# Eight-core two-layer transformer block: a new opening order, low halves made by TensorE and ScalarE, and a shorter closing normalization

### Which function is being tuned?

```python
xn = layernorm(x)
x = x + attn_rel(xn) + ffn0(xn)     # layer 0
xn = layernorm(x)
x = x + attn(xn) + ffn1(xn)         # layer 1

def attn_rel(h):                    # q, k, v: h @ W.T + b, by heads
    s = (q @ k.T + einsum('ld,lrd->lr', q, dist_emb[clip(r - l, -64, 8) + 64])) / sqrt(8)
    return softmax(s) @ v @ Wo.T + bo

def ffn0(h):
    n = layernorm(h) * g1 + be1
    y = h + n + (n @ mix_w + mix_b)
    n = layernorm(y) * g2 + be2
    p = softmax(n @ router_w)       # kept where it is among the top 2
    return y + sum_e p_e * (silu(n @ w1[e] + b1[e]) @ w2[e] + b2[e])

def ffn1(h):
    o1 = layernorm(h + attn16(h)) * ln1_g + ln1_b
    return layernorm(o1 + sum_e gate_e * (gelu(o1 @ We1[e] + be1[e]) @ We2[e] + be2[e])) * ln2_g + ln2_b
```

### What does the change do?

- Loads: the five rows come as one partition of 2.5 KB in place of 128 copies, and a product with a column of ones (`widen_rows`) on TensorE with two copies on ScalarE (`take_rows`) makes the 128 copies. The spread pattern is no longer loaded but made by GpSimd from the unit matrix. The column biases move from ScalarE's queue to SyncE's. The value weights are third in ScalarE's queue and were fifth.
- GpSimd makes the root of the second normalization ahead of the copy of the key weights, after two small jobs and `far`.
- Low parts of the first sequence: for three of the four pairs TensorE adds minus the high part onto the projection in PSUM (`minus_k`, `minus_q`), and ScalarE adds the bias and rounds. `q_low.0` and the second sequence stay on VectorE.
- The closing normalization takes its subtraction and gain (`centre_acc`) ahead of the wait for the root, and joins the scaling with the last addition.
- The orders of all five engines are written anew, from first to last; `fill` has 24 products where it had 31 (9 at the start, where it had 10, and fifteen later).

Core of the diff (each "..." leaves lines out):

```diff
     "tensor": """
-        fill.10 turn_x.0 fill.2 q.0 v.0 k.0 turn_n1.0 k.1 q.1 spread.0 spread.1 fill.3 spread.2 fill.1 spread.3 fill.1
-        mix.0 fill.2 scores.0 scores.1 spread.4 scores.2 scores.3 turn_max.0 spread.5 turn_max.1 spread.6 subtract.0
-        subtract.1 spread.7 scores.4 scores.5 turn_x.1 scores.6 scores.7 turn_hid.0 values.0 k.2 turn_max.2 up.0
-        turn_values.0 up.1 subtract.2 logits.0 up.2 turn_max.3 scores.8 v.1 up.3 subtract.3 scores.9 up.4 turn_n1.1
...
+        fill.9 turn_x.0 widen_rows.0 v.0 q.0 q.1 turn_n1.0 k.0 k.1 mix.0 minus_k.0 minus_q.1 minus_k.1 spread.0 spread.1
+        fill.3 turn_x.1 fill.2 spread.2 spread.3 fill.2 k.2 scores.0 scores.1 scores.2 turn_hid.0 scores.3 up.0 logits.0
+        turn_max.0 up.1 turn_max.1 spread.4 subtract.0 up.2 spread.5 subtract.1 scores.4 scores.5 up.3 values.0 scores.6
+        scores.7 turn_values.0 q.2 up.4 down.0 down.1 q.3 down.2 turn_max.2 down.3 turn_max.3 up.5 k.3 subtract.2
+        subtract.3 up.6 down.4 down.5 spread.6 up.7 values.1 spread.7 up.8 turn_values.1 spread.8 scores.8 scores.9
...
+        turn_ao.2 score.12 score.13 o.2 values.13 score.14 turn_values.12 v.4 values.14 turn_values.13 turn_hid.2
+        score.15 turn_values.14 logits.2 up.32 values.15 qk.5 most.16 most.17 up.33 turn_values.15 fill.8 up.34 down.32
+        most.18 most.19 up.35 turn_ao.3 down.33 up.36 most.20 most.21 o.3 down.34 down.35 up.37 most.22 most.23
...
     "scalar": """
-        copy_wq.0 take_x.0 high_q.0 high_k.0 take_n1.0 high_k.1 high_q.1 exp.0 exp.1 take_x.1 take_hid.0 take_values.0
-        high_k.2 hidden.0 tanh.0 hidden.1 exp.2 tanh.1 router_exp.0 hidden.2 tanh.2 hidden.3 exp.3 tanh.3 hidden.4
...
+        copy_wq.0 take_x.0 take_rows.0 high_q.0 high_q.1 take_n1.0 high_k.0 high_k.1 k_low.0 q_low.1 k_low.1 take_x.1
+        high_k.2 take_hid.0 hidden.0 tanh.0 hidden.1 router_exp.0 tanh.1 exp.0 hidden.2 exp.1 tanh.2 hidden.3 tanh.3
+        take_values.0 high_q.2 hidden.4 tanh.4 high_q.3 hidden.5 tanh.5 high_k.3 exp.2 hidden.6 exp.3 tanh.6 hidden.7
...
     "vector": """
-        var_x.0 norm_x.0 var_n1.0 norm_n1.0 bias0.0 take_v.0 q_low.0 k_low.0 var_x.1 mask_spread.0 mask_spread.1
-        mask_spread.2 mask_spread.3 add_mix.0 q_low.1 partial_max.0 partial_max.1 mask_spread.4 partial_max.2
-        minus_max.0 partial_max.3 mask_spread.5 minus_max.1 norm_x.1 mask_spread.6 var_x1.0 mask_spread.7 k_low.1
-        norm_x1.0 partial_max.4 var_n1.1 partial_max.5 partial_max.6 partial_max.7 minus_max.2 k_low.2 norm_n1.1 bias0.1
...
+        var_x.0 norm_x.0 var_n1.0 norm_n1.0 take_v.0 bias0.0 var_x.1 q_low.0 add_mix.0 norm_x.1 mask_spread.0 var_x1.0
+        mask_spread.1 mask_spread.2 mask_spread.3 norm_x1.0 var_n1.1 k_low.2 partial_max.0 partial_max.1 partial_max.2
+        partial_max.3 minus_max.0 take_logits.0 silu.0 minus_max.1 mask_spread.4 silu.1 router.0 mask_spread.5 compare.0
+        silu.2 choose.0 partial_max.4 silu.3 partial_max.5 divide.0 partial_max.6 norm_n1.1 q_low.2 silu.4 add.0
...
+        norm_x1.3 divide.21 divide.22 take_logits.3 divide.23 router.3 compare.3 add.22 choose.3 add.23 var_acc.2
+        centre_acc.2 norm_acc.2 add.24 add.25 add_b2.3 add.26 add.27 add.28 add.29 add.30 add.31 var_acc.3 add_o.5
+        centre_acc.3 norm_acc.3
     "gpsimd": """
-        root.0 copy_wk.0 root.1 far.0 spread_copy.0 gain_n1.0 place.0 mask.0 mask.1 half_b1.0 root.2 mask.2 shift.0
-        shift.1 root.3 root.4 mask.3 shift.2 shift.3 gain_n1.1 shift.4 root.5 shift.5 mask.4 shift.6 clear.2 mask.5
-        shift.7 shift.8 mask.6 shift.9 shift.10 mask.7 shift.11 shift.12 shift.13 root.6 clear.3 shift.14 shift.15
-        root.7 clear.4 root.8 clear.5 gain_hid.2 root.9 gain_hid.3 root.10 root.11
+        root.0 negate.0 spread_copy.0 far.0 root.1 copy_wk.0 gain_n1.0 root.2 mask.0 mask.1 half_b1.0 root.3 root.4
+        mask.2 shift.0 shift.1 mask.3 place.0 shift.2 shift.3 shift.4 mask.4 shift.5 shift.6 clear.2 shift.7 gain_n1.1
+        mask.5 root.5 shift.8 mask.6 shift.9 shift.10 mask.7 shift.11 shift.12 root.6 shift.13 shift.14 clear.3 shift.15
+        root.7 clear.4 root.8 gain_hid.2 clear.5 root.9 gain_hid.3 root.10 root.11
     """,
 }
 
...
-        spread_once = sb("spread_once", [2 * GD, GH * P])
+        rows_once = sb("rows_once", [1, FIRST_ROWS * D])
+        negative = sb("negative", [P, PAIR, P], f32r)
...
             load(sp, x0_loaded, X[:, 0:T, :], x[:, 0:T, :])
             load(sp, wq_loaded, wq_once[:, :, :].rearrange("p g c -> p (g c)"), a["L0_attn_Wq"])
+            load(sp, cols_loaded, cols[:, :], a["cols"])
+            load(sp, rows_loaded, rows_once[:, :], a["rows"][0:FIRST_ROWS].rearrange("(o r) d -> o (r d)", o=1))
             load(sp, mix_loaded, mixw[:, :], a["L0_ffn_mix_w"])
-            load(sp, rows_loaded, rows[:, 0:FIRST_ROWS, :], a["rows"][0:FIRST_ROWS].partition_broadcast(P))
             load(sp, rel_loaded, far[:, :], a["far"])
             load(sp, rel_loaded, toep[:, :], a["toep"])
             load(sp, x1_loaded, X[:, T:, :], x[:, T:, :])
...
             load(act, eye_loaded, eye[:, :], a["eye"])
             load(act, wk_loaded, wk_once[:, :, :].rearrange("p g c -> p (g c)"), a["L0_attn_Wk"])
-            load(act, cols_loaded, cols[:, :], a["cols"])
-            load(act, spread_loaded, spread_once[:, :], a["spread"])
             load(act, wv_loaded, wv[:, 0, :], a["L0_attn_Wv"])
             load(act, const_loaded, const[:, :], a["const"])
...
+            def low_half(bank, pair, parts, bias, lo, less, split, sums):
+
+                act.wait_ge(less.sem, pair + 1 - sums)
+                if pair > 0:
+                    act.wait_ge(split.sem, pair)
+                rows_ = slice(lo, lo + GD)
+                for g in (2 * pair, 2 * pair + 1):
+                    last = act.activation(parts[rows_, 0, g, :], bank[rows_, (g % 2) * L:(g % 2 + 1) * L], ACT.Identity,
+                                          bias=bias[rows_, g:g + 1])
+                last.then_inc(split.sem, 1)
+
...
+                elif what == "k_low":
+                    low_half(projected(0, "k", i), i, ks, bk, 2 * GD, k_less, k_split, 0)
+                elif what == "q_low":
+                    low_half(projected(0, "q", i), i, qs, bq, GD, q_less, q_split, 1)
+                elif what == "take_rows":
+                    act.wait_ge(rows_widened, 1)
+                    act.activation(rows[:, 0:4, :], score[0][:, 512:1024].rearrange("p (r d) -> p r d", r=4), ACT.Copy)
+                    act.activation(rows[:, 4, :], down_bank[:, 0:D], ACT.Copy).then_inc(rows_ready, 1)
...
+            pool.memset(negative[:, :, :].bitcast(f32), 0.0).then_inc(negative_ready, 1)
             pool.wait_ge(zero_ready, 1)
+            pool.wait_ge(negative_ready, 1)
...
                 elif what == "spread_copy":
 
-                    pool.wait_ge(spread_loaded, counts[spread_loaded])
-                    pool.tensor_copy(spread[0:2 * GD, :, :], spread_once[:, :].rearrange("p (h c) -> p h c", h=GH)
-                                     ).then_inc(spread_ready, 1)
-                    pool.wait_ge(spread_ready, 1)
+                    pool.wait_ge(eye_loaded, counts[eye_loaded])
+                    for half_ in range(2):
+                        own = slice(half_ * GD, (half_ + 1) * GD)
+                        pool.tensor_copy(spread[own, :, :].rearrange("p h (r d) -> p h r d", d=HD),
+                                         eye[own, own].rearrange("p (h d) -> p h d", d=HD).unsqueeze(2).broadcast_to(
+                                             (GD, GH, RHO, HD))).then_inc(spread_ready, 1)
+                        pool.wait_ge(spread_ready, half_ + 1)
+                elif what == "negate":
+
+                    pool.wait_ge(eye_loaded, counts[eye_loaded])
+                    for j, own in enumerate((slice(GD, 2 * GD), slice(2 * GD, 3 * GD))):
+                        pool.tensor_scalar(negative[own, j, own], eye[own, own], -1.0, None, ALU.mult).then_inc(negative_ready, 1)
+                        pool.wait_ge(negative_ready, 2 + j)
...
                 for g in (2 * pair, 2 * pair + 1):
                     last = pe.matmul(bank[:, (g % 2) * L:(g % 2 + 1) * L], w[:, g, :], xT[:, SEQUENCE_OF[att], :],
-                                     start=True, stop=True)
+                                     start=g % 2 == 0, stop=True, skip_group_check=True)
                 last.then_inc(done.sem, 1)
+
+            def less_high(bank, which, pair):
+
+                parts, taken, less = ((qs, q_taken, q_less), (ks, k_taken, k_less))[which]
+                pe.wait_ge(negative_ready, 3)
+                pe.wait_ge(taken.sem, taken.at(0, pair + 1))
+                for g in (2 * pair, 2 * pair + 1):
+                    last = pe.matmul(bank[:, (g % 2) * L:(g % 2 + 1) * L], negative[:, which, :], parts[:, 0, g, :],
+                                     start=False, stop=True, skip_group_check=True)
```

(102 more changed lines are left out.)

49 lines of the change are left out of this document (4 added, 45 removed).

### What did one profiled run look like?

How to read it: one execution, slowest core, us unless ns; L and a number is a source line. 1 busy time by engine, 2 the same in 40 slices (tenths; PEclk the granted TensorE clock), 3 DMA queues, 4 the chain that set the end, 5 groups by cost and what they waited for, 6 DMA issues and landing times.

```text
span 280.7 us, 6295 instructions; the slowest of 8 cores (276.3 to 280.7 us)
## 1 busy us (share of the span) xinstructions
PE 257.7 (92%) x2387; PEld 216.9 (77%) x2387; DVE 189.9 (68%) x474; ACT 157.8 (56%) x309; POOL 62.2 (22%) x70
## 2 busy tenths in 40 slices
PE   6478799999999989999999999989999999999991
PEld 4367678898978879868887876777788777989990
DVE  3388998997877668798999963458887114264224
ACT  2140258472742654768427687992335999992530
POOL 6276551341552332051000020400000003000000
PEclk9889799999999999999999999999999999999998
DMA  4889898000000000045100000131300000000000
GB/s 97 251 225 278 150 289 262 2 2 0 1 2 2 0 2 0 2 154 164 60 2 19 2 21 0 77 116 75 112 4 19 21 2 2 2 0 19 4 0 19
DMA packets 13516, 17.27 MB, mean 62 GB/s; under 512 B 2016, under 2 KB 8560, under 8 KB 13488
## 3 DMA queue, kind: packets, MB, share of 16 engines
q1 hardware_dynamic: 12688, 16.50, 20.5%
q10 hardware_dynamic: 800, 0.39, 0.5%
HBM read 14.00 MB, written 2.36 MB: 58 GB/s over the span
## 4 chain that ended last, share of the span: by engine, by line
PE 73%; DVE 10%; DMA 6%; ACT 4%; issue 3%; SPq 1%; POOL 1%; ACTq 1%; DVEq 0%; POOLq 0%
PE up_bank L1065 13%; PE down_bank L1084 10%; PE value_bank L1084 9%; PE score L1065 6%; PE score L916 5%; PE value_bank L983 4%; DMA wv<-in_L_attn_Wv 3%; PE small L848 3%; PE score L1017 3%; PE score L957 3%; PE value_bank L976 3%; PE score L1031 2%; PE score L903 2%; DVE pm L1276 2%; PE small L840 2%
## 5 line engine op out<-in xcount | busy, mean ns | idle before, releaser
L593 ACT ACTIVATE probs<-score 128x1024 f32<-128x1024 f32 x48 | 47.7, 1023 | 17.8 <-PE score L957 13.7
L1065 PE MATMUL up_bank<-hidT,w 128*128 128x256 f32 x176 | 46.9, 389 | 0.8 <-ACT half_up L568 0.4
L1316 DVE TENSOR_REDUCE most<-score 128x4 f32<-128x1024 f32 x32 | 38.1, 1221 | 5.3 <-PE score L1017 3.8
L715 POOL TENSOR_TENSOR rstd<-ve,half 128x2 f32<-128x2 f32 x12 | 8.6, 720 | 148.6 <-DVE ve L1216 148.5
L568 ACT ACTIVATE half_up<-up_bank,half_b 128x256 f32<-128x256 f32 x64 | 26.9, 474 | 24.4 <-PE up_bank L1065 22.1
L1065 PEld LDWEIGHTS up_bank<-hidT,w 128*128 128x128 f32 x176 | 30.2, 190 | 6.3 <-ACT half_up L568 1.8
L1084 PE MATMUL down_bank<-w,hT 128*128 128x128 f32 x256 | 32.9, 277 | 0.0
L1084 PE MATMUL value_bank<-w,hT 128*128 128x128 f32 x256 | 32.8, 277 | 0.0
L1084 PEld LDWEIGHTS down_bank<-w,hT 128*128 128x128 f32 x256 | 31.1, 192 | 1.5 <-issue 0.2
L1084 PEld LDWEIGHTS value_bank<-w,hT 128*128 128x128 f32 x256 | 30.9, 192 | 1.1
L1395 DVE SCALAR_TENSOR_TENSOR hT<-tanh_up,half_up 128x512 f32<-128x512 f32 x32 | 22.4, 705 | 3.7 <-ACT tanh_up L576 2.9
(11 more groups left out here) (174 smaller groups left out, 415.0 us busy)
## 6 DMA issues: line engine op xcount, KB each, us to landing
w<-in_L_ffn_w SPq DMA_DIRECT2D x2, 1024.0 KB, 11.5
w<-in_L_ffn_We SPq DMA_DIRECT2D x2, 1024.0 KB, 12.0
by_head<-halves SPq DMA_DIRECT2D x4, 512.0 KB, 2.9
ks<-by_head SPq DMA_DIRECT2D x12, 128.0 KB, 2.7
qs<-by_head SPq DMA_DIRECT2D x12, 128.0 KB, 2.7
qs<-mostT SPq DMA_DIRECT2D x4, 128.0 KB, 2.6
rows<-in_rows SPq DMA_DIRECT2D x1, 448.0 KB, 6.4
rows<-in_rows SPq DMA_DIRECT2D x1, 320.0 KB, 9.5
```

The costliest lines, as they stand in the source:

```text
L593: act.activation(probs[:, x % KEPT, :], src[:, :], ACT.Exp, scale=SCALE).then_inc(probs_ready.sem, 1)
L1065: last = pe.matmul(hidden_bank(i)[:, (ft % 2) * L:(ft % 2 + 1) * L], w1[:, layer_of(f), e, ft * P:(ft + 1) * P], hidT[:, f % B, :], start= ...
L1316: v.tensor_reduce(most[:, att % 2, :, PAIR * jp:PAIR * jp + PAIR, g].rearrange("p t e -> p e t"), score_of(("most", m)).rearrange("p (e t ...
```

### How fast was the old version?

| what | us |
|---|---|
| median of 3 runs (lowest, highest) | 283.36 (280.56, 283.61) |
| the profiled execution, its own time | 282.46 |
| span of the profile, slowest core | 280.7 |
| spans of the eight cores | 276.3 to 280.7 |
| TensorE matmul busy | 257.7 (92%) |
| VectorE busy | 189.9 (68%) |
| ScalarE busy | 157.8 (56%) |
| GpSimd busy | 62.2 (22%) |

### What happened to the run time?

Change in run time: +0.81%.

Over 20 runs of each, the median went from 282.27 us to 284.71 us; the ratio is 1.0081, with a 95% interval of 1.0056 to 1.0105. The change made the kernel slower by 0.8%, where 1.9% faster was forecast.

What follows compares the result with a forecast made beforehand. The prediction took TensorE to bound the kernel from about 30 to 274 us, with VectorE close behind early. From 283.4 us it took 4.5 us (opening) and 0.9 us (end), giving about 278.0 us, range 273.5 to 282.5 us.

Steps and rivals of the forecast that it cites:

- up to 1 us for seven of them: Idle products on TensorE: seven fewer give up to 1 us, set against the subtracting products and the widening.
- The wait for the value weights would vanish, 3 us: Opening: the value projection's wait for weights landing at 12.21 us nearly vanishes; keys start near 10 us, about 3 us sooner.
- First scores near 17 us: Opening: first scores come at about 17 us instead of 22.46 us, with three splits moved from VectorE to ScalarE.
- An earlier opening lasts (4.5 of 5 us), as TensorE's work is fixed: After the first scores: some 4.5 of 5 us gained lasts, since mostly a fixed amount of TensorE work follows.
- The strongest rival in the prediction: All engines' new orders: TensorE waits mid-span for VectorE or GpSimd; 6 us of waits give 284 us; no separate chance.
- The subtracting products and the widening cost up to 1 us: TensorE's added work: six subtracting products and the widening cost about what seven fewer idle products give, up to 1 us.
- The closing normalization, 0.9 us: End of kernel, behind the root: two short operations of about 0.6 us remain of three, a gain of 0.9 us.

### Why was the prediction wrong?

The forecast was 278.0 us, from an opening shorter by 4.5 us and an end shorter by 0.9 us. Measured: 284.71 us against 282.27 us.

**Main cause of the loss: a late wait with no idle products ahead of it any more.** Near 185 us TensorE waits for copies of the queries of layer 1. The kernel before had groups of idle products (products whose result nobody reads) ahead of this wait; the new order has one group behind it. Cores 4 and 6 then waited 1.64 and 1.88 us, and their TensorE fell to a granted clock of 0.50 from about 186 to 193 us. From the scores behind the wait to the next scores of the same kind they took 9.0 and 8.9 us, the six cores that kept their clock 6.1 us: the drop cost some 2.8 us. They ended last, at 280.5 and 280.7 us. Cores 1 and 5, which had no wait there, ended at 275.1 and 274.9 us; that is not the drop alone, as cores 3 and 7 had no wait either and ended at 277.0 and 278.9 us. As the slowest of eight cores sets the time, a drop on some of them is enough: cores with a mean clock below 0.975 went from 0.05 to 0.63 per run, the slowest core from 280.2 to 282.0 us. With only the kernel before's late idle products put behind the wait the ratio was 1.0078, as much as the whole loss, though there the median core lost too (277.9 to 280.6 us). With the changed kernel's group put ahead of the wait no core fell, and the ratio went from 1.0081 to 1.0034: somewhat more than half of the loss. The prediction counted the idle products as time to be saved (up to 1 us for seven of them) and did not ask what stands behind each group. The Trainium skill (TensorE: Matmul & The Clock Gate, "What's actually happening") says that the array's clock goes by how busy it has been recently; the rows agree in that each drop near 186 us came with a wait. But core 2 waited 1.72 us and kept its clock at 1.00, and in the kernel before one core waited 1.91 us behind its idle products and kept it too, so the length of the wait alone doesn't tell which core falls.

**No gain to set against it.** The forecast took 4.5 us from the opening, and this is the term that failed: the typical core's span went from 277.9 to 277.6 us. Step by step:

- *The wait for the value weights would vanish, 3 us.* It did vanish, but its length was that of one core. The profile of the slowest core showed the value projection at 12.21 us behind a wait of 3.43 us; the other seven cores of that execution waited 0 to 1.64 us and began it between 8.68 and 10.39 us. The median moved from 9.65 to 7.89 us, 1.8 us. A term was read from the core with the longest wait and taken for the kernel's.
- *First scores near 17 us.* Their median went from 19.7 to 24.2 us (the 22.46 us that the forecast started from were the slowest core's). In the new order VectorE takes a second sequence's normalization ahead of masking the spread queries, and that normalization and the addition ahead of it stood still behind GpSimd's masks (rows in the last section); TensorE takes that sequence's turn and key projection ahead of the scores. With the masking put first and these two items put behind the first scores they came at 21.3 us, so this is 2.9 of the 4.5 us.
- *An earlier opening lasts (4.5 of 5 us), as TensorE's work is fixed.* This is the step that failed as an idea. With all new parts and the old orders the fourth group of scores came 1.3 us sooner, the first product of the probabilities with the values 0.2 us sooner, the eighth exponential no sooner (79.0 against 78.8 us), and the ratio was 1.0039 (0.999 to 1.0088): behind the scores TensorE waited up to 0.83 us for GpSimd on every core. With the new orders and the masks put first the first scores came 2.9 us sooner than in the changed kernel and the first product with the values 1.3 us later: TensorE then waited 2.2 us for VectorE, and its granted clock was 0.77 to 0.93 between 30 and 45 us, where the changed kernel has 1.00. The ratio was 1.0118. The time when scores start isn't what the end hangs on, but how long TensorE is idle, at which clock it works and what it has to do in all. Its idle time up to 30 us fell by 1.0 us (median of the cores 7.8 us before, 6.8 us after), and between 45 and 90 us it grew by 2.8 us (0.6 us before; 2.5 to 3.8 us after, median 3.4 us). Core 3 before, then core 3 of the changed kernel (us, busy us of TensorE's products, its weight loads, VectorE, ScalarE, GpSimd, clock, DMA share, GB/s):

```profile
45.00:60.00 15.00, 14.94 (x130) 13.21 (x129) 13.89 (x38) 9.77 (x21) 5.52 (x6) 1.00 0.14 40
60.00:75.00 15.00, 14.99 (x110) 13.58 (x108) 11.91 (x27) 7.33 (x15) 6.10 (x5) 1.00 0.00 1
75.00:90.00 15.00, 14.50 (x151) 12.48 (x152) 11.36 (x24) 5.17 (x10) 6.10 (x5) 1.00 0.01 2
```

```profile
45.00:60.00 15.00, 13.69 (x113) 11.81 (x113) 12.17 (x28) 9.33 (x19) 2.50 (x5) 1.00 0.01 3
60.00:75.00 15.00, 14.19 (x132) 12.93 (x131) 11.95 (x25) 5.15 (x9) 5.37 (x4) 1.00 0.00 0
75.00:90.00 15.00, 13.34 (x94) 11.65 (x93) 12.62 (x27) 7.84 (x13) 8.73 (x9) 1.00 0.01 2
```

  The idle time of the three stretches is 0.06 + 0.01 + 0.50 = 0.57 us before and 1.31 + 0.81 + 1.66 = 3.78 us after. The waits of TensorE there, on the fastest core, core 5, between 30 and 90 us (us in total, times, longest; DVEq is VectorE's queue of instructions):

```profile
PE small L888 <- DVEq L1251: 1.4, 1, 1.4
PE small L914 <- DVEq L1251: 1.0, 2, 0.5
PE down_bank L992 <- DVE pm L1336: 0.7, 1, 0.7
PE down_bank L992 <- DVEq L1472: 0.6, 1, 0.6
PE up_bank L1107 <- ACT half_up L581: 0.5, 1, 0.5
```

  Four of the five are waits for VectorE. The strongest rival in the prediction named just this (new orders that put an item ahead of one that isn't ready, 6 us of waits, 284 us). Between 45 and 90 us such waits took 2.8 us more from the typical core than before, and with it more than the 1.0 us of idle time that the opening had given; that the time came so close to 284 us is partly luck, as the slowest cores lost by the clock behind a later wait, which the rival did not have.
- *The subtracting products and the widening cost up to 1 us.* With the new parts in the old orders the widening (which makes the 128 copies of the rows) took 8.42 - 7.15 = 1.27 us of TensorE on one core, from its start to the next item, and the six subtracting products 15.47 - 14.43 = 1.04 us on the slowest core of the changed kernel: 2.3 us of work that the old kernel had not, where idle time was to be saved.
- *The closing normalization, 0.9 us.* Right in kind: from the end of the root to the store 1.59 us became 0.93 us, 0.66 us gained.

What stays open: the time of a run less its longest span rose from 1.8 to 2.3 us. This goes with the new parts and not with the orders (2.8 us with the new parts and the old orders, 1.8 us with only the old kernel's idle products moved), but no run here shows which part does it. Nor is it shown why the 512 KB transfer to memory that the copies wait for took 4.6 to 4.8 us on four cores (0, 2, 4, 6) and 3.2 us on the others, where the kernel before took 2.6 to 2.9 us on all eight. The three long waits are on cores of that four, and 3.2 to 5.0 us stand in the profile of each kernel with the new orders, 2.6 to 2.9 us in each with the old ones. A drop doesn't need them: with only the old kernel's idle products put behind the wait the transfer took 2.6 to 2.9 us, and five cores fell. That TensorE's wait for GpSimd uses up the lead with the old orders is read from one profile and was not tried alone; the added products can't be what uses it up there, as they stand ahead of the first scores.

### What carries over to other kernels?

On several cores at once, read a term from the profile of more than one core before it goes into a sum: a wait that is so long on the slowest core alone is no property of the kernel, and a change that leaves the median core as it is can still lose by widening the spread. Idle products are worth what stands behind them: before one is moved, look at which wait it covers, and at the granted clock behind that wait on all cores. When an engine is busy for most of the span, an earlier start is worth only the idle time and the time at half clock that it takes away from that engine in sum, not the microseconds by which the first result comes sooner.

### What did the runs show of the hardware?

VectorE stood still behind GpSimd's masks. Core 6 of the changed kernel, in the timeline:

```profile
14.78 3.93 POOL L764 TENSOR_TENSOR qm<-qs,const 128x1024 fp32r<-128x1024 f32 x2
...
15.09 1.86 DVE L1257 TENSOR_TENSOR x<-x,xn 128x256 f32<-128x256 f32 x1
...
16.99 2.09 DVE L1274 TENSOR_SCALAR xn<-X,mv,rstd 128x128 f32<-128x128 f32 x2
```

The addition ended at 16.95 us, after about half of the 3.93 us of the two masks, and the scaling at 19.08 us, behind the end of the second at 18.71 us. On all eight cores the addition took 1.43 to 1.86 us and the scaling 2.09 us beside the masks. In the kernel before the same addition took 0.42 to 0.46 us on the four cores where it stood at or behind the end of the masks, and 0.58 to 0.75 us on the four where they still ran; core 6 of the changed kernel shows the same scaling form at 0.60 us a little later. VectorE's masking of spread queries, which reads one side from PSUM, took 0.69 us beside the same masks in the kernel before. The Trainium skill (SBUF — State Buffer, "Who interferes with whom") says that a VectorE instruction with two inputs in SBUF contends with a GpSimd instruction that reads SBUF, and that one with at most one input there, outside the two-port modes, does not; the addition and the masking agree. The Trainium skill says in the same place that a `tensor_scalar`, as the scaling is, can enter a two-port mode, and that in such a mode whoever issues first has the shared ports for the whole instruction; the scaling's rows fit this, but in which mode it ran no row shows.
